# Accumulating transfers in place of x1 loads, residual adds and beta adds in a GNN and expert kernel

## The chip, the cores and the metric

The kernel runs on one core of one Trainium2 chip. The metric is the device time of one execution in microseconds (us). The engines are named as in the profile: PE (TensorE matmul), PEld (its weight loads), DVE (VectorE), ACT (ScalarE), POOL (GpSimd) and SP (SyncE). A q behind a name is that engine's own queue of DMA issues and register work.

## What is computed

x has 8 batches (B) of 1024 tokens (N) with 128 features (D), in float32.

```python
x = x + gnn(layernorm(x), adj, nodemask, ...)   # x1: 5 layers, A.T @ (h @ W_l) and a GRU cell
x = x + ffn(layernorm(x), ...)                  # 2 of 8 experts for a batch, gelu, mixed by weight
# the ffn ends with its own norm of (mixture + its input):
out = (out - mu) * rsqrt(var + 1e-5) * gamma + beta
```

With z = layernorm(x1), the result is x1 + beta + gamma * norm(experts(z) + z). The experts of a batch are chosen from the mean of its z.

## The kernel before

Matmuls with float32 data are made of three products of a rounded part (hi) and a rest (lo); making hi is ACT's work, making lo is DVE's.

**Phase 1** (to about 705 us) runs the GNN over pairs of batches, the two batches (lanes) and their halves (512 tokens) by turns, four slots for each of five layers. The loop over the first three pairs runs the same instructions; the last pair is written out and also splits the experts' weights into `w_split_dram`. At the end of a batch DVE puts x1 into `xbuf[lane]` (L858, `x1_done`) and takes its statistics. GpSimd's `norm_out` then makes z from it (L126, L128, L132), stores z (L369), folds its token blocks to a sum for the router (L370 to L374), adds beta to `xbuf` (L375), stores that to `x1_dram` (L378), waits for both stores and loads the next x into `xbuf` (L381). After lane 1 it normalises the x of the next pair. The x1 of the last two batches (6 and 7) stays in `xbuf[0]` and `xbuf[1]`, and their z goes to `xn[0]` and `xn[1]`.

**Phase 2** starts with the router, a chain of small steps (`dve_step`, `pe_step`, `act_step`). SP fetches the weights of the chosen experts into `w_sel`. Meanwhile GpSimd makes `xn[0]` (L1252) and DVE `xn[1]` (`last_z`, L1487), and GpSimd adds beta to both `xbuf` (L1258). Then, for each batch b, come eight steps u: half h = u // 4, expert k, half of the hidden features f. In each step:

- PE: three matmuls of the first layer for step u + 3 (L1300 to L1302), three of the second for u (L1313 to L1315), and in some steps four transposes (L1279, L1288).
- ACT: gelu (L1378) and g_hi (L1382) for u + 2, at u = 0 and 4 the copy of a mixture yT (L1371), at u = 2 and 6 the rounding of tokens (L1365).
- DVE: g_lo for u + 2 (L1420), at u = 3 and 7 `split_tokens` (L1415), at u = 2 and 6 `add_residual` with statistics (L1432, L105, L110), at u = 1 and 5 `apply_norm` (L1441) of the half before.
- GpSimd, for each half: the product with gamma (`times_gamma`, L1242), the inverse deviation of the next half (L118, and a power, L120), and `add_x` (L1248), which adds x1 with beta from `x_res`, loaded from `x1_dram`.
- SP: gathers of weights for b + 2, stores of finished halves (L1196), loads of x_res (L1199) and z (L1202), in one written order.

Each engine works through its list in order. A half's buffer `res` has four copies (`RES`). The last batch is finished by DVE itself (L1465 with gamma, L1475 `last_sum` with rstd and x1), and its two halves are stored by SP (L1229) behind the last store of batch 6.

Of the kernel before, what the change touches and what calls it, by code (L numbers as in the profile page):

```python
# [5 lines left out]
ALU = mybir.AluOpType  # L6
ACT = mybir.ActivationFunctionType
F32 = mybir.dt.float32
# [5 lines left out]
P = 128  # L14
LN_EPS = 1e-5
TOP_K = 2
# [13 lines left out]
def build_gnn_ffn(nc, x, adj, nodemask, gnn_w, w_ih, w_hh, b_ih, b_hh, Wr, br, W1, b1, W2, b2, gamma, beta, out):  # L30
# [13 lines left out]
    UNITS = 2 * TOP_K * FB  # L44
    CAPACITY = float(-(-B * N * 5 // (4 * E)))
# [4 lines left out]
    x1_dram = nc.dram_tensor("x1_dram", [B, N, D], F32, kind="Internal").ap()  # L50
# [9 lines left out]
    with ExitStack() as whole:  # L60
# [28 lines left out]
        z_loaded = [sem(f"z_loaded{i}") for i in range(3)]  # L89
        zt_done, zt_hi_done, zt_split = sem("zt_done"), sem("zt_hi_done"), sem("zt_split")  # L90
# [45 lines left out]
        with ExitStack() as phase1:  # L136
# [90 lines left out]
            with ExitStack() as stage1:  # L227
# [18 lines left out]
                x1z_stored, x_beta_added = sem("x1z_stored"), sem("x_beta_added")  # L246
# [26 lines left out]
                def _(sp):  # L273
# [82 lines left out]
                    pair(PAIRS - 1, True)  # L356

                @block.gpsimd
                def _(pool):
                    def norm_out(p, lane, number):  # L360
# [3 lines left out]
                        detach(pool)  # L364
                        norm_apply(pool, KB, xbuf[lane], z_nat, mv2[lane], rstd, stats_done, number + 1,
# [9 lines left out]
                        nc.gpsimd.tensor_tensor(xbuf[lane][:], xbuf[lane][:], beta_all[:].unsqueeze(1).to_broadcast([P, KB, D]), ALU.add).then_inc(x_beta_added, 1)  # L375
                        pool.wait_ge(x_beta_added, b + 1)
                        detach(pool)
                        pool.dma_start(batch(x1_dram, b), xbuf[lane][:]).then_inc(x1z_stored, 16)  # L378
                        pool.wait_ge(x1z_stored, 32 * b + 32)
                        pool.wait_ge(fold_step, 3 * b + 3)  # L380
                        pool.dma_start(xbuf[lane][:], batch(x, b + 2)).then_inc(xbuf_loaded[lane], 16)  # L381

# [50 lines left out]
                    for n in range(4):  # L433
# [5 lines left out]
                                                rstd_last[lane][:, hblocks(h)], ALU.mult).then_inc(last_step, 1)  # L439

# [647 lines left out]
        with ExitStack() as phase2:  # L1088
# [5 lines left out]
            x_res = [sb(f"x_res{i}", [P, KB, D]) for i in range(2)]  # L1094
# [12 lines left out]
            x_res_loaded = [sem(f"x_res_loaded{i}") for i in range(2)]  # L1107
# [23 lines left out]
            last_out = sem("last_out")  # L1131
# [12 lines left out]
            def residual_x(b):  # L1144

                return x_res[b % 2] if b < STORED else xbuf[b - STORED]

# [6 lines left out]

            def wait_residual_x(eng, b):

                if b < STORED:
                    eng.wait_ge(x_res_loaded[b % 2], 16 * (b // 2 + 1))
                else:
                    eng.wait_ge(x_last_beta, b - STORED + 1)  # L1160
# [21 lines left out]
            def _(sp):  # L1182
# [10 lines left out]
                def store(b, h):  # L1193
                    n = 2 * b + h
                    sp.wait_ge(out_step, 2 * n + 2)
                    sp.dma_start(batch(out, b)[:, hblocks(h), :], half_res(b, h)[:]).then_inc(out_stored[n % RES], 16)  # L1196

                def load_x(b):
                    sp.dma_start(x_res[b % 2][:], batch(x1_dram, b)).then_inc(x_res_loaded[b % 2], 16)  # L1199

# [4 lines left out]
                first = [sp.value_load(top_i[0:1, k:k + 1], min_val=0, max_val=E - 1) for k in range(TOP_K)]  # L1205
                for layer in range(2):
                    for k in range(TOP_K):
                        fetch(0, k, layer, first[k])
# [3 lines left out]
                for b in range(2):  # L1212
                    load_x(b)
                for b in range(B):
                    if b + 2 < B:
                        sp.wait_ge(y_mm, 2 * b + 2)
                        gather(b + 2)
                    if b > 0:
                        store(b - 1, 1)
                        if b + 1 < STORED:  # L1220
                            load_x(b + 1)
# [346 lines left out]
```

## Time and profile before

| what | value |
|---|---|
| median of 3 runs | 848.54 us (848.48 to 848.9) |
| the profiled execution, its own time | 848.31 us |
| its span in the profile | 846.7 us |
| PE busy | 796.1 us, 94% of the span |
| DVE busy | 664.4 us, 78% |
| ACT busy | 459.2 us, 54% |
| POOL busy | 278.9 us, 33% |
| mean granted clock of TensorE | 0.979 |

The profile is of one execution; its rows are in us from the start of the span. Busy shares are averages over both phases, whose limits differ. Matmul ends are modelled, and a DMA issued from POOL shows there as an instruction whose duration is the issue, not the transfer.

### The profile page before, as it was taken

How to read it: one execution, taken by the hardware profiler on the slowest of the kernel's cores; microseconds unless marked ns; L12 is line 12 of the kernel's file. 1: busy time of each engine (PE TensorE's matmuls, PEld its weight loads, DVE VectorE, ACT ScalarE, POOL GpSimd, SP SyncE). 2: the span in 40 equal slices, each digit the busy share in tenths (PEclk: the TensorE clock that was granted, in tenths of full speed). 3: DMA queues.
4: the chain of work that ended last, by engine and by line, in shares of the span. 5: the costliest groups of instructions: out<-in, count | busy, mean ns of one | idle time of the engine just before them, and what ended most of it. 6: DMA issues, size and time to landing. Idle time of an engine off the chain costs nothing. (4 is left out here: it accounts for less than half of the span.)

```text
span 846.7 us, 12236 instructions
## 1 busy us (share of the span) xinstructions
PE 796.1 (94%) x3707; PEld 648.6 (77%) x3707; DVE 664.4 (78%) x1378; ACT 459.2 (54%) x706; POOL 278.9 (33%) x282
## 2 busy tenths in 40 slices
PE   5999999999999999999999999999999997999983
PEld 3777888888778888887788888888888875777762
DVE  6878776778987767789877677878776685899996
ACT  3735444576344445763444458645554343898982
POOL 2454000007773000077730000772000014376776
PEclk9999999999999999999999999999999995999997
DMA  9761223212632132125322321234323003356422
GB/s 298 266 206 69 94 71 108 99 39 69 186 118 93 68 111 87 49 68 186 118 93 68 111 79 57 60 114 149 131 99 93 19 1 118 108 161 187 125 87 63
DMA packets 61519, 91.57 MB, mean 108 GB/s; under 512 B 4578, under 2 KB 38066, under 8 KB 61490
## 3 DMA queue, kind: packets, MB, share of 16 engines
q1 hardware_dynamic: 56578, 76.51, 27.8%
q0 software_dynamic: 4032, 14.68, 5.6%
q8 instruction: 13, 0.21, 0.1%
q10 hardware_dynamic: 880, 0.04, 0.1%
q14 instruction: 16, 0.13, 0.0%
HBM read 74.57 MB, written 16.65 MB: 108 GB/s over the span
## 5 line engine op out<-in xcount | busy, mean ns | idle before, releaser
L466 PE MATMUL ps_agg<-a_mat,nat_hi 128*128 128x512 f32 x608 | 238.1, 392 | 1.7 <-DVE nat_lo L911 1.7
L466 PE MATMUL ps_agg<-a_mat,nat_lo 128*128 128x512 f32 x608 | 236.7, 389 | 0.0
L466 PEld LDWEIGHTS ps_agg<-a_mat,nat_hi 128*128 128x128 f32 x608 | 114.1, 188 | 26.1 <-DVE nat_lo L911 2.5
L466 PEld LDWEIGHTS ps_agg<-a_mat,nat_lo 128*128 128x128 f32 x608 | 114.2, 188 | 23.5
L724 ACT ACTIVATE hT_hi<-hT 128x512 fp32r<-128x512 f32 x62 | 39.2, 632 | 141.5 <-DVE hT L942 141.5
L126 POOL TENSOR_SCALAR rstd<-mv 128x8 f32<-128x8 f32 x12 | 4.9, 405 | 335.9 <-DVE mv L110 334.9
L900 DVE SCALAR_TENSOR_TENSOR cand<-ps_hn,bias_hh,cand 128x512 f32<-128x512 f32 x78 | 58.5, 749 | 70.1 <-ACT cand L691 69.9
L707 ACT ACTIVATE cand<-cand,bias_ih 128x512 f32<-128x512 f32 x78 | 56.6, 725 | 92.9 <-DVE cand L903 92.9
L691 ACT ACTIVATE cand<-ps_r,bias_rz 128x512 f32<-128x512 f32 x78 | 53.6, 688 | 78.8 <-PE ps_r L484 78.2
L952 DVE TENSOR_TENSOR hT_lo<-hT,hT_hi 128x512 fp32r<-128x512 f32 x62 | 47.5, 766 | 39.5 <-ACT hT_hi L724 39.5
L484 PE MATMUL ps_in<-agg_hi,w_cur 128*128 128x512 f32 x160 | 69.5, 435 | 0.0
L484 PE MATMUL ps_r<-hT_hi,w_hhT 128*128 128x512 f32 x160 | 62.6, 391 | 2.5 <-DVE agg_lo L990 2.4
L892 DVE TENSOR_TENSOR agg_lo<-ps_agg,agg_hi 128x512 fp32r<-128x512 f32 x77 | 52.8, 686 | 14.8 <-ACT agg_hi L689 14.3
L484 PE MATMUL ps_z<-hT_hi,w_hhT 128*128 128x512 f32 x160 | 63.1, 394 | 0.0
L484 PE MATMUL ps_z<-agg_hi,w_cur 128*128 128x512 f32 x160 | 62.9, 393 | 0.0
L484 PE MATMUL ps_r<-agg_hi,w_cur 128*128 128x512 f32 x160 | 62.6, 391 | 0.0
L484 PE MATMUL ps_hn<-hT_hi,w_hhT 128*128 128x512 f32 x160 | 62.3, 389 | 0.0
L940 DVE TENSOR_TENSOR gate_z<-gate_z,diff 128x512 f32<-128x512 f32 x78 | 55.3, 709 | 8.2
L937 DVE TENSOR_TENSOR diff<-hT,cand 128x512 f32<-128x512 f32 x78 | 58.3, 747 | 2.9 <-ACT cand L707 2.9
L903 DVE TENSOR_TENSOR cand<-ps_in,cand 128x512 f32<-128x512 f32 x78 | 54.0, 692 | 8.4 <-PE ps_in L484 0.6
L942 DVE TENSOR_TENSOR hT<-cand,gate_z 128x512 f32<-128x512 f32 x78 | 55.7, 714 | 2.7
L454 PE MATMUL ps_t<-ident,hT 128*128 128x128 f32 x320 | 48.9, 275 | 7.7 <-DVE hT L942 6.2
(243 smaller groups left out, 1790.4 us busy)
## 6 DMA issues: line engine op xcount, KB each, us to landing
a_raw<-in_adj_dram SPq DMA_DIRECT2D x50, 512.0 KB, 3.4
w_cur<-wc_dram SPq DMA_DIRECT2D x38, 384.0 KB, 3.7
w_sel<-w_split_dram SPq DMA_DIRECT2D x32, 256.0 KB, 3.4
a_next<-in_adj_dram SPq DMA_DIRECT2D x8, 512.0 KB, 8.4
xbuf<-in_x_dram POOLq DMA_DIRECT2D x8, 512.0 KB, 5.2
w_split_dram<-a_next POOLq DMA_DIRECT2D x8, 512.0 KB, 3.7
out_dram<-res SPq DMA_DIRECT2D x16, 256.0 KB, 2.3
xn<-in_x_dram SPq DMA_DIRECT2D x7, 512.0 KB, 5.3
```

The lines of the kernel that those rows point to most:

```text
L454: tr = nc.tensor.transpose(ps_t[h][:, k * P:(k + 1) * P], hT[lane][:, h * HW + k * P:h * HW + (k + 1) * P], ident[:])
L466: mm = nc.tensor.matmul(ps_agg[h][:], part[lane][:, k, :], a_mat[lane][:, k, half(h)], start=(k == 0 and part is nat_hi), stop=(k == KB - ...
L484: mm = nc.tensor.matmul(ps[:], a, b, start=(n == 0), stop=(n == len(terms) - 1))
L691: nc.scalar.activation(cand[h][:], ps_r[:], ACT.Sigmoid, bias=bias_rz[:, 0:1]).then_inc(r_act, 1)
L707: nc.scalar.activation(cand[h][:], cand[h][:], ACT.Tanh, bias=bias_ih[:, 2:3]).then_inc(n_act, 1)
L892: nc.vector.tensor_tensor(agg_lo[1 - h][:], ps_agg[1 - h][:], exact(agg_hi[1 - h][:]), ALU.subtract).then_inc(agg_split, 1)
L900: nc.vector.scalar_tensor_tensor(cand[h][:], ps_hn[:], bias_hh[:, 2:3], cand[h][:], ALU.add, ALU.mult).then_inc(cand_done, 1)
L903: nc.vector.tensor_tensor(cand[h][:], ps_in[:], cand[h][:], ALU.add).then_inc(pre_done, 1)
L937: nc.vector.tensor_tensor(diff[:], hT[lane][:, half(h)], cand[h][:], ALU.subtract).then_inc(diff_done, 1)
L940: nc.vector.tensor_tensor(gate_z[h][:], gate_z[h][:], diff[:], ALU.mult).then_inc(zd_done, 1)
L942: nc.vector.tensor_tensor(hT[lane][:, half(h)], cand[h][:], gate_z[h][:], ALU.add).then_inc(h_done, 1)
L952: nc.vector.tensor_tensor(hT_lo[lane][:, half(h)], hT[lane][:, half(h)], exact(hT_hi[lane][:, half(h)]), ALU.subtract).then_inc(hT_ready[l ...
```

## The change

x1 is stored to `out` itself, before the norm. Beta is then added to it by an accumulating DMA (the transfer reads its target, adds and writes), and each finished half, already multiplied by gamma, is added by another. So `x1_dram`, `x_res`, its loads, `add_x` and the beta adds on GpSimd are gone; the accumulating transfers are all issued from GpSimd. For batch 7 the accumulating transfer puts beta into `xbuf[1]` in SBUF. Three of the eight blocks of `xn[0]` are made at the end of phase 1 (`EARLY`), the last four of `xn[1]` in steps 0 to 3 of batch 0, and SP issues the first weight fetch before it reads the second expert's number.

```diff
+    EARLY = 3
...
-    x1_dram = nc.dram_tensor("x1_dram", [B, N, D], F32, kind="Internal").ap()
...
+                    sp.wait_ge(x1_done, 4 * (PAIRS - 1) + 2)
+                    sp.dma_start(batch(out, B - 2), xbuf[0][:]).then_inc(x1_last_stored, 16)
...
+                    def add_beta(b):
+
+                        pool.dma_start(batch(out, b), beta_all[:].unsqueeze(1).to_broadcast([P, KB, D]), accum_op=ALU.add).then_inc(beta_added, 16)
...
                     def norm_out(p, lane, number):
 
                         b = 2 * p + lane
                         pool.wait_ge(x1_done, 2 * b + 2)
                         detach(pool)
+                        pool.dma_start(batch(out, b), xbuf[lane][:]).then_inc(x1z_stored, 16)
                         norm_apply(pool, KB, xbuf[lane], z_nat, mv2[lane], rstd, stats_done, number + 1,
                                    norm_step, 2 * number + 1, ln2_done)
...
                         pool.wait_ge(fold_step, 3 * b + 2)
                         nc.gpsimd.tensor_tensor(zsum[:, b, :], z_fold[:, 0, :], z_fold[:, 1, :], ALU.add).then_inc(fold_step, 1)
-                        nc.gpsimd.tensor_tensor(xbuf[lane][:], xbuf[lane][:], beta_all[:].unsqueeze(1).to_broadcast([P, KB, D]), ALU.add).then_inc(x_beta_added, 1)
-                        pool.wait_ge(x_beta_added, b + 1)
-                        detach(pool)
-                        pool.dma_start(batch(x1_dram, b), xbuf[lane][:]).then_inc(x1z_stored, 16)
                         pool.wait_ge(x1z_stored, 32 * b + 32)
                         pool.wait_ge(fold_step, 3 * b + 3)
                         pool.dma_start(xbuf[lane][:], batch(x, b + 2)).then_inc(xbuf_loaded[lane], 16)
+                        add_beta(b)
...
+                    for k in range(EARLY):
+                        nc.gpsimd.tensor_scalar(xn[0][:, k, :], xbuf[0][:, k, :], mv2[0][:, k, 0:1], rstd_last[0][:, k:k + 1],
+                                                ALU.subtract, ALU.mult)
...
-            def residual_x(b):
-
-                return x_res[b % 2] if b < STORED else xbuf[b - STORED]
-
             def wait_tokens(eng, b):
 
                 if b < STORED:
                     eng.wait_ge(z_loaded[b % 3], 16 * (b // 3 + 1))
                 else:
                     eng.wait_ge(z_last_done[b - STORED], 1)
-
-            def wait_residual_x(eng, b):
-
-                if b < STORED:
-                    eng.wait_ge(x_res_loaded[b % 2], 16 * (b // 2 + 1))
-                else:
-                    eng.wait_ge(x_last_beta, b - STORED + 1)
...
-                def store(b, h):
-                    n = 2 * b + h
-                    sp.wait_ge(out_step, 2 * n + 2)
-                    sp.dma_start(batch(out, b)[:, hblocks(h), :], half_res(b, h)[:]).then_inc(out_stored[n % RES], 16)
-
-                def load_x(b):
-                    sp.dma_start(x_res[b % 2][:], batch(x1_dram, b)).then_inc(x_res_loaded[b % 2], 16)
...
                 sp.wait_ge(dve_step, 8)
-                first = [sp.value_load(top_i[0:1, k:k + 1], min_val=0, max_val=E - 1) for k in range(TOP_K)]
-                for layer in range(2):
-                    for k in range(TOP_K):
-                        fetch(0, k, layer, first[k])
+                first = []
+                for k in range(TOP_K):
+                    first.append(sp.value_load(top_i[0:1, k:k + 1], min_val=0, max_val=E - 1))
+                    fetch(0, k, 0, first[k])
+                for k in range(TOP_K):
+                    fetch(0, k, 1, first[k])
                 sp.wait_ge(dve_step, 16)
                 gather(1)
                 load_z(2)
-                for b in range(2):
-                    load_x(b)
-                for b in range(B):
-                    if b + 2 < B:
-                        sp.wait_ge(y_mm, 2 * b + 2)
-                        gather(b + 2)
-                    if b > 0:
-                        store(b - 1, 1)
-                        if b + 1 < STORED:
-                            load_x(b + 1)
+                for b in range(B - 2):
+                    sp.wait_ge(y_mm, 2 * b + 2)
+                    gather(b + 2)
                     if b + 3 < STORED:
                         sp.wait_ge(res_added, 2 * b + 2)
                         load_z(b + 3)
-                    if b < LAST_B:
-                        store(b, 0)
                 for h in range(2):
                     sp.wait_ge(last_out, h + 1)
-                    sp.dma_start(batch(out, LAST_B)[:, hblocks(h), :], half_res(LAST_B, h)[:]).then_inc(out_stored[(2 * LAST_B + h) % RES], 16)
+                    sp.dma_start(batch(out, LAST_B)[:, hblocks(h), :], half_res(LAST_B, h)[:]).then_inc(last_stored, 16)
                 for n in range(RES):
-                    sp.wait_ge(out_stored[n], 16 * (2 * B // RES))
+                    sp.wait_ge(out_stored[n], 16 * (2 * LAST_B // RES + (1 if n < 2 * LAST_B % RES else 0)))
+                sp.wait_ge(last_stored, 32)
...
-                def add_x(b, h):
+                def store(b, h):
+
                     n = 2 * b + h
-                    pool.wait_ge(out_step, 2 * n + 1)
-                    wait_residual_x(pool, b)
-                    nc.gpsimd.tensor_tensor(half_res(b, h)[:], half_res(b, h)[:], residual_x(b)[:, hblocks(h), :], ALU.add).then_inc(out_step, 1)
+                    pool.wait_ge(out_step, n + 1)
+                    if h == 0 and b == 0:
+                        pool.wait_ge(beta_added, 16 * (B - 1))
+                    pool.dma_start(batch(out, b)[:, hblocks(h), :], half_res(b, h)[:], accum_op=ALU.add).then_inc(out_stored[n % RES], 16)
 
                 pool.wait_ge(dve_step, 8)
-                for k in range(KB):
+                for k in range(EARLY, KB):
                     ins = nc.gpsimd.tensor_scalar(xn[0][:, k, :], xbuf[0][:, k, :], mv2[0][:, k, 0:1], rstd_last[0][:, k:k + 1],
                                                   ALU.subtract, ALU.mult)
                 ins.then_inc(z_last_done[0], 1)
                 pool.wait_ge(z_last_done[0], 1)
                 pool.wait_ge(z_last_done[1], 1)
-                for n in range(2):
-                    nc.gpsimd.tensor_tensor(xbuf[n][:], xbuf[n][:], beta_all[:].unsqueeze(1).to_broadcast([P, KB, D]), ALU.add).then_inc(x_last_beta, 1)
+                pool.wait_ge(x1_last_stored, 16)
+                pool.dma_start(batch(out, B - 2), beta_all[:].unsqueeze(1).to_broadcast([P, KB, D]), accum_op=ALU.add).then_inc(beta_added, 16)
+                pool.dma_start(xbuf[1][:], beta_all[:].unsqueeze(1).to_broadcast([P, KB, D]), accum_op=ALU.add).then_inc(x_last_beta, 16)
                 deviations(0, 0)
...
                 for b in range(LAST_B):
                     times_gamma(b, 0)
                     deviations(b, 1)
-                    add_x(b, 0)
+                    store(b, 0)
...
-                    add_x(b, 1)
+                    store(b, 1)
...
                     if not (last and u + 2 >= UNITS):
                         split_activations(*ahead(b, u, 2))
+                    if b == 0 and u < KB - 4:
+                        ins = last_z(range(4 + u, 5 + u))
+                        if 5 + u == KB:
+                            ins.then_inc(z_last_done[1], 1)
...
+                    dve.wait_ge(x_last_beta, 16)
                     for k in range(HK):
                         ins = nc.vector.scalar_tensor_tensor(target[:, k, :], target[:, k, :], rstdb[h][:, k:k + 1],
-                                                             residual_x(LAST_B)[:, h * HK + k, :], ALU.mult, ALU.add)
+                                                             xbuf[1][:, h * HK + k, :], ALU.mult, ALU.add)
                     ins.then_inc(last_out, 1)
...
                 dve.wait_ge(pe_step, 5)
                 step_done(nc.vector.tensor_copy(wd_T[:], ps_t8[0:E, C:C + B]), 23)
                 step_done(nc.vector.tensor_copy(top_w_all[:], ps_bc[:, 0:C]), 24)
+                split_activations(0, 0)
                 dve.wait_ge(pe_step, 6)
                 step_done(nc.vector.tensor_copy(b2_mix[:], ps_sel[:, FB * C:FB * C + B]), 25)
-                last_z(range(4, KB)).then_inc(z_last_done[1], 1)
-                split_activations(0, 0)
                 split_activations(0, 1)
```

## Rows read from the trace of the kernel before

**Rows 1.** The page's head.
```profile
span 846.7 us, 12236 instructions
```

**Rows 2.** Waits of PE from 190 to 262 us: total, times, longest.
```profile
PE ps_t L454 <- DVE hT L942: 1.9, 1, 1.9
PE ps_agg L466 <- DVE nat_lo L911: 0.8, 1, 0.8
```

**Rows 3.** Timelines of DVE and POOL, 229 to 236 us: start, duration, instructions.
```profile
229.26 1.70 DVE L937 TENSOR_TENSOR diff<-hT,cand 128x512 f32<-128x512 f32 x1
233.71 2.05 DVE L952 TENSOR_TENSOR hT_lo<-hT,hT_hi 128x512 fp32r<-128x512 f32 x1 [0.76 <-ACT hT_hi L724]
...
229.10 1.30 POOL L370 TENSOR_TENSOR z_fold<-z_nat 128x512 f32<-128x512 f32 x1
232.37 2.84 POOL L375 TENSOR_TENSOR xbuf<-xbuf,beta_all 128x1024 f32<-128x1024 f32 x1
```

**Rows 4.** Busy time by engine in one steady half batch.
```profile
753.94:761.21 7.27, 6.63 (x34) 5.22 (x33) 7.08 (x20) 6.50 (x11) 5.16 (x5) 1.00 0.66 184
```
The columns are: stretch and length, then busy time (and instructions) of PE, PEld, DVE, ACT and POOL, PE's granted clock, DMA share, GB/s.

**Rows 5.** The chain that ended last, around 759 us: start, duration, what.
```profile
759.35 0.35 issue
759.70 0.85 DVE res L1441 x3
```

**Rows 6.** Timelines of DVE and POOL, 758 to 762 us.
```profile
758.47 2.08 DVE L1441 TENSOR_SCALAR res<-res,mvb,rstdb 128x128 f32<-128x128 f32 x4
760.47 0.74 DVE L1420 SCALAR_TENSOR_TENSOR g_lo<-act_out,top_w_all,g_hi 128x512 fp32r<-128x512 f32 x1
...
758.10 1.59 POOL L1248 TENSOR_TENSOR res<-res,x_res 128x512 f32<-128x512 f32 x1
760.63 1.74 POOL L1242 TENSOR_TENSOR res<-res,gamma_all 128x512 f32<-128x512 f32 x1 [0.94 <-DVE res L1441]
```

**Rows 7.** Timeline of ACT: the first, fourth and fifteenth copy of a mixture, of sixteen.
```profile
728.13 0.67 ACT L1371 ACTIVATE yT<-ps_y,b_mix 128x512 f32<-128x512 f32 x1
...
747.68 0.67 ACT L1371 ACTIVATE yT<-ps_y,b_mix 128x512 f32<-128x512 f32 x1
...
828.23 0.67 ACT L1371 ACTIVATE yT<-ps_y,b_mix 128x512 f32<-128x512 f32 x1
```

**Rows 8.** Timelines at the opening of batch 0, 717 to 726 us.
```profile
717.60 1.11 DVE L1487 TENSOR_SCALAR xn<-xbuf,mv,rstd_last 128x128 f32<-128x128 f32 x4
718.63 7.66 DVE L1420 SCALAR_TENSOR_TENSOR g_lo<-act_out,top_w_all,g_hi 128x512 fp32r<-128x512 f32 x5
...
718.66 0.63 PE L1300 MATMUL ps_l<-a_mat,w_sel 128*128 128x512 f32 x1
...
718.87 5.55 POOL L1258 TENSOR_TENSOR xbuf<-xbuf,beta_all 128x1024 f32<-128x1024 f32 x2 [3.68 <-DVE xn L1487]
...
725.11 0.47 PE L1313 MATMUL ps_y<-g_hi,w_sel 128*128 128x512 f32 x1 [0.78 <-DVE g_lo L1420]
```

**Rows 9.** Timelines of DVE and POOL around a DMA issued from POOL.
```profile
212.53 0.69 DVE L940 TENSOR_TENSOR gate_z<-gate_z,diff 128x512 f32<-128x512 f32 x1
...
212.57 0.90 POOL L378 DMA_DIRECT2D x_dram<-xbuf  x1 [0.69 <-POOL xbuf L375]
```

**Rows 10.** Timeline of POOL and SP after the router's choice.
```profile
708.85 6.34 POOL L1252 TENSOR_SCALAR xn<-xbuf,mv,rstd_last 128x128 f32<-128x128 f32 x8 [5.80 <-DVE top_i L1503]
...
710.29 5.17 SPq L1185 DMA_DIRECT2D w_sel<-w_split_dram  x8
```

**Rows 11.** DMA issues by tile: KB each, median us to landing.
```profile
z_dram<-z_nat POOLq DMA_DIRECT2D x6, 512.0 KB, 3.9
```

**Rows 12.** Timeline of the end.
```profile
838.72 3.40 POOL L1248 TENSOR_TENSOR res<-res,xbuf 128x512 f32<-128x512 f32 x1
838.81 2.18 DVE L1475 SCALAR_TENSOR_TENSOR res<-res,rstdb,xbuf 128x128 f32<-128x128 f32 x8
842.56 1.09 SPq L1229 DMA_DIRECT2D out_dram<-res  x2
```

More of the change, by code:

```diff
@@ L89, in build_gnn_ffn @@
         z_loaded = [sem(f"z_loaded{i}") for i in range(3)]
+        beta_added, x1_last_stored = sem("beta_added"), sem("x1_last_stored")
         zt_done, zt_hi_done, zt_split = sem("zt_done"), sem("zt_hi_done"), sem("zt_split")
@@ L245, in build_gnn_ffn @@
                 x1_done, ln2_done, fold_step = sem("x1_done"), sem("ln2_done"), sem("fold_step")
-                x1z_stored, x_beta_added = sem("x1z_stored"), sem("x_beta_added")
+                x1z_stored = sem("x1z_stored")
                 we_loaded = [sem(f"we_loaded{r}") for r in range(2)]
@@ L1093, in build_gnn_ffn @@
             z_tok.append(sb("z_tok2", [P, KB, D]))
-            x_res = [sb(f"x_res{i}", [P, KB, D]) for i in range(2)]
             act_out = [sb(f"act_out{i}", [P, HW]) for i in range(4)]
@@ L1106, in build_gnn_ffn @@
             expert_row = sb("expert_row", [1, C], U32)
-            x_res_loaded = [sem(f"x_res_loaded{i}") for i in range(2)]
             logit_max, total, inv_total = (sb(n, [B, 3]) for n in ("logit_max", "total", "inv_total"))
@@ L1130, in build_gnn_ffn @@
             out_step, rstd_step, rstd_done, out_normed = (sem(n) for n in ("out_step", "rstd_step", "rstd_done", "out_normed"))
-            last_out = sem("last_out")
+            last_out, last_stored = sem("last_out"), sem("last_stored")
             out_stored = [sem(f"out_stored{n}") for n in range(RES)]
```

## Prediction, written before the changed kernel was run

> **What bounds the kernel now.** I read the page first for the span, then the second part of the kernel (phase 2, the expert layers, from about 706 us) by stretches, then the chain that ended last, and only then the engines' own timelines where the chain named one. The profiled execution took 848.31 us, 1.61 more than its span [rows 1]; the median of the runs shown is 848.54. My sum is made against 848.31.
>
> Phase 1 (the GNN, up to about 700 us) is TensorE's. Apart from its opening, PE waits there in two places of any size, in the first and second of the three passes of the pair loop: 1.9 us for hT and 0.8 us for nat_lo near 231 and 238 us [rows 2]; the same two rows come back near 401 and 408 us, and the third pass has neither. The timelines say why [rows 3]: VectorE's diff, with both inputs in SBUF, takes 1.70 us where this form takes 0.69 undisturbed [rows 9], and it lies beside GpSimd's first z_fold; hT_lo takes 2.05 us and lies beside GpSimd's add of beta to xbuf (L375, 2.84 us), ending as that ends.
>
> Phase 2 is VectorE's. In a steady stretch of one half batch (7.27 us) DVE is busy 7.08 us, PE 6.63, ACT 6.50 [rows 4]. In the chain there is a piece called "issue" of 0.35 us inside apply_norm (L1441), and the rest of L1441 starts at 759.70 [rows 5]. GpSimd's add_x (L1248) ran from 758.10 for 1.59 us, so it ended at 759.69 [rows 6]: DVE stood until it was over. The four instructions took 2.08 us instead of 1.11, the time of four tensor_scalar of the same shape with GpSimd idle [rows 6, 8]. That is 0.97 us lost in each half. The Trainium skill says the same, with a name for it (SBUF — State Buffer, Who interferes with whom): the two engines share a port pair that is locked for a whole instruction, and the one that issues second blocks.
>
> How fast can a half be without it? ACT's copies of the mixture (L1371) mark the halves [rows 7]: from 728.13 to 747.68 there are three, 6.52 us each, with PE and ACT both nearly full and DVE only building up its backlog; from 747.68 to 828.23 there are eleven, 7.32 us each.
>
> **The change part by part.**
>
> 1. *Phase 1.* The 128x1024 add of beta leaves GpSimd; the store of x1 is issued before the norm, in time in which GpSimd waits for statistics anyway; one DMA issue (add_beta) is added behind the load of x. An issue of 512 KB holds GpSimd 0.90 us and DVE beside it is not slowed: gate_z, two SBUF inputs, 0.69 us at 212.53 [rows 9]. Lane 0 saves the add, about 2.4 us plus 0.7 until the store, and waits for a DMA issued earlier, but pays 0.9 twice more before lane 1's norm; I make lane 1's norm start about 4 us earlier. Its folds then move from 229.10 to about 225, where DVE works on one SBUF input or none (L900, L903, L911, statistics). The hT wait shrinks from 1.87 to about 0.5 (the statistics ahead of diff still delay it) and the nat_lo wait goes: 2.1 us a pass, twice, about 4.0 us. Bounds: 0, if the folds meet another pair of DVE inputs, and 5.4, both waits gone twice. PE is the bound there, so a wait removed is time removed. Earlier GpSimd work that nobody waits for gives nothing more.
>
> 2. *End of phase 1.* Three blocks of xn[0] are put on GpSimd after 703.05 us, about 0.8 us each (eight take 6.34 [rows 10]); they end near 705.5, and the phase began at about 705.6. Cost 0, at most 0.3. SP's store of x1 of batch 6 waits on work done long before: 0.
>
> 3. *Opening of phase 2.* The second value is now read after the first fetch is issued. GpSimd and SP wait for the same step; GpSimd starts at 708.85, SP's first fetch at 710.29 [rows 10], so two values cost about 1.4 us, and PE's first product waits for that fetch; I take 0.6 us, between 0 and 0.7. Then DVE: four blocks of xn[1] (1.11 us) stood ahead of the first g_lo, and the second and third g_lo lay beside GpSimd's two adds of beta (5.55 us): five g_lo took 7.66 us, where one alone takes 0.74 [rows 6, 8]. PE began its fourth first product at 718.66 and its third second product at 725.11 [rows 8], 6.45 us apart. In between lie that product, about 1.0 us at its first matmul's pace (0.63 us, where later ones take 0.47 and less), and four products with four transposes, which is half of a half batch's matmuls: at most 6.52 / 2 = 3.26 us [rows 7]. So 4.25 us of work, and 2.2 us of waiting that goes when the adds are gone and the blocks lie in later gaps, since ACT had each g_hi ready long before DVE came to it. With the fetch 2.8. The four blocks in steps 0 to 3 cost DVE 0.28 us each where it has no residual work yet: 0 on the path. GpSimd now waits for the last of them (about 722), and behind that wait stand two beta DMAs and the first deviations, wanted only near 731: hidden.
>
> 4. *Steady halves.* add_x (1.59 us) is replaced by an accumulating store issued at the same place, right after the power, so beside apply_norm. DVE's work falls to 7.27 - 0.97 = 6.30 us a half, under the 6.52 that ACT and PE together need. I take 6.6, since DVE is then close behind ACT. Over eleven halves: 11 x (7.32 - 6.6) = 7.9 us. Ends: 6.5 and 7.32. The price of an accumulating issue for 256 KB is in no row; the nearest is 0.90 us for 512 KB [rows 9], so 0.45 to 0.9, and double that if source and target each want descriptors, 0.9 to 1.8, about the 1.6 us that GpSimd then has free before the next gamma. The gamma product stays; it starts at 760.63, just after DVE's next g_lo, and GpSimd is the one who waits (1.74 us) [rows 6]. SP loses its stores and x_res loads, so gathers are issued no later. A res buffer must be stored before its reuse four halves on: 26 us for a path that uses about 15 with the transfer; a plain 512 KB store lands in 3.9 us [rows 11], and even three times that fits.
>
> 5. *Tail.* GpSimd's last add_x waited for DVE's last_sum and ran 3.40 us to 842.12; only then did SP come to the last stores, issued at 842.56 and 843.1 [rows 12]. Now SP waits for last_out alone: DVE ends at 840.99, so the last issue falls from 843.1 to about 841.05. Of this 2.05 I take 2.0. The last accumulating store is issued at about 838.8 and may take up to twice 3.9 us: 846.6, which would leave the tail as it is. Likelier 4 to 5, hidden.
>
> Sum: 4.0 + 2.8 + 7.9 + 2.0 = 16.7 us; 848.31 - 16.7 = **831.6 us**.
>
> **Rivals.**
>
> *The store takes the place of the add (0.15).* GpSimd's descriptor work may hold what apply_norm needs. Against: the unslowed gate_z [rows 9]; but tensor_scalar is another form, and no row shows that beside an issue. At the full 0.97 us a half the steady gain is gone: 831.6 + 7.9 = 839.5.
>
> *Phase 1 keeps its waits (0.12).* Folds moved by 4 us meet other DVE work, or start where they did: 835.6.
>
> *The accumulating transfers land late (0.05).* They read their target before they write; if that makes 256 KB last 8 us, only the tail suffers, 833.6, beyond 12 us res buffers too: about 838.
>
> *GpSimd becomes the bound: slower (0.06).* Place: the issue of the stores in phase 2. GpSimd's other work is 5.16 - 1.60 = 3.6 us a half [rows 4, 6] plus 0.3 of signals. The other gains are 8.8 us, or 0.63 for each of 14 stores, so from 7.32 - 3.9 + 0.63 = 4.05 us an issue the kernel is slower; at 4.5 us it is about 855. For it: apply_norm runs just then. Against: four times and more the nearest row. The Trainium skill (SBUF — State Buffer, SBUF: two separate sides) speaks for this one: while VectorE is in a two-port mode GpSimd can't write descriptors, with about 3.1 us instead of 0.62 for one transfer. By that figure, as an estimate, an issue would still stay under the 4.05, and the time would be near my forecast.
>
> *It does nothing (0.02):* DVE's stall is only taken over by a wait for g_hi: near 847.
>
> **How the numbers follow.** The forecast itself has 0.60, with its own range 827 to 836: the phase-1 term from 5.4 to 1, the halves from 6.5 to 6.9 us. The phase-1 and late-landing rivals lie within 840, and so does the store rival. The low end, 826, adds what is not in the sum: DVE without backlog in the last half. So 826 to 840 leaves out the last two rivals and the tails, under 2 in 10. A measurement of this kernel tells about 0.2% (1.7 us) from no change. Faster: 0.60 + 0.15 + 0.12 + 0.05 = 0.92; same 0.02; slower 0.06.
>
> **What would show it.** Right: L1441 four at 1.1 us, no "issue" in them, L1371 every 6.5 to 6.7 us, chain through ACT; g_lo at 0.74 from the first; PE's rows for hT near 231 and 401 under 1 us; SP's last store about 1 us after DVE's last. Wrong: L1441 still near 2 us beside the DMA of res; GpSimd issues over 2 us with L1242 late; L1432 waiting for a DMA; a new PE wait in phase 1; a span that ends with an accumulating store.

## The result, and the profile after

The changed kernel takes 830.38 us, the median of 4 runs (830.16 to 831.57); the kernel before took 848.72 on the same chip (4 runs, 848.48 to 849.96). The ratio is 0.978, 95% interval 0.9766 to 0.9795: faster, 18.3 us. The forecast was 831.6, range 826 to 840. The profiled execution took 831.57 us with a span of 830.0; the spans of the other three are 828.6 to 828.9.

The page of the changed kernel, its head [rows 1] and the busy time by engine:

```profile
span 830.0 us, 12205 instructions
...
PE 794.8 (96%) x3707; PEld 649.8 (78%) x3707; DVE 640.6 (77%) x1378; ACT 457.9 (55%) x706; POOL 266.4 (32%) x282
```

Where the time went is read between marks that both kernels have. The first three are DVE's write of x1 (xbuf, L858 before, L866 after) in the first pair and in the last, and the router's first product on PE; the rest are ACT's copies of the mixture, yT(0) to yT(14).

| stretch | before | after | difference | forecast |
|---|---|---|---|---|
| span's start to x1 of the first pair | 190.71 | 192.05 | +1.3 | 0 |
| phase 1: to x1 of the last pair | 507.98 | 501.21 | -6.8 | -4.0 |
| end of phase 1: to the router's first product | 7.26 | 8.46 | +1.2 | 0 |
| router and opening: to yT(0) | 22.18 | 19.96 | -2.2 | -2.8 |
| yT(0) to yT(3) | 19.55 | 19.57 | 0 | 0 |
| yT(3) to yT(14), eleven halves | 80.55 | 72.24 | -8.3 | -7.9 |
| tail: yT(14) to the end | 18.47 | 16.51 | -2.0 | -2.0 |

Before rounding, the differences sum to -16.7. The first line isn't the change's: the mark lies at 190.7 to 192.2 us in the kernel before, e1 and e9, whose phase 1 is the same, and at 190.9 to 192.8 in the changed kernel and its variants. Without it the two profiles are 18.0 us apart, close to the 18.3 of the medians.

**Phase 1.** PE's waits from 190 to 262 us [rows 2]. Neither row of before is left; the one below is in both kernels:

```profile
PE ps_t L462 <- DVE hT_lo L856: 0.4, 1, 0.4
```

DVE and POOL in the same part of a pass [rows 3], start and duration:

```profile
230.00 0.66 DVE L945 TENSOR_TENSOR diff<-hT,cand 128x512 f32<-128x512 f32 x1
230.77 0.69 DVE L948 TENSOR_TENSOR gate_z<-gate_z,diff 128x512 f32<-128x512 f32 x1
231.49 0.69 DVE L950 TENSOR_TENSOR hT<-cand,gate_z 128x512 f32<-128x512 f32 x1
...
225.88 1.31 POOL L378 TENSOR_TENSOR z_fold<-z_nat 128x512 f32<-128x512 f32 x1
230.75 1.63 POOL L365 DMA_DIRECT2D out_dram<-beta_all  x1
```

diff takes 0.66 us instead of 1.70, since the fold that it lay beside now runs 4.6 us earlier, counted from x1 of the first pair. gate_z and hT have two inputs in SBUF and lie beside the accumulating issue of beta: 0.69 us each, undisturbed.

**End of phase 1.** The last reduction on DVE, PE's next product, POOL's last work, and (second part, from the source view of L228: count, duration in ns, start) the drains at the barrier between the phases:

```profile
700.01 0.18 DVE L1092 TENSOR_REDUCE sumT<-ps_agg 128x2 f32<-128x18 f32 x1 [2.97 <-PE ps_agg L666]
...
701.72 0.20 PE L1315 MATMUL ps_l<-Wr_sb,sumT 128*8 128x8 f32 x2 [1.74 <-PEq L228]
...
697.60 2.36 POOL L446 TENSOR_SCALAR xn<-xbuf,mv,rstd_last 128x128 f32<-128x128 f32 x3
...
L228 POOLq DRAIN  x1: 4042/4042/4042, 697.4 to 697.4; - x1
...
L228 DVEq DRAIN  x1: 216/216/216, 700.0 to 700.0; - x1
```

DVE's drain is over at 700.2. POOL's ends at 701.4, 1.5 us after its last block of xn, which ended at 699.96. PE starts at 701.72.

**Opening of phase 2.** POOL and SP after the router's choice [rows 10], and the two products whose distance the forecast used [rows 8]. DVE's FIND_INDEX8, the choice itself, starts at 704.37; SP's first fetch follows by 1.14 us, before by 1.70:

```profile
704.37 0.15 DVE L1492 FIND_INDEX8 top_i<-top,rw 8x8 uint32<-8x8 f32 x1
...
705.51 3.68 SPq L1180 DMA_DIRECT2D w_sel<-w_split_dram  x5
...
713.53 0.75 DVE L1404 SCALAR_TENSOR_TENSOR g_lo<-act_out,top_w_all,g_hi 128x512 fp32r<-128x512 f32 x1 [0.86 <-ACT g_hi L1366]
...
713.85 0.63 PE L1284 MATMUL ps_l<-a_mat,w_sel 128*128 128x512 f32 x1
...
718.75 0.40 PE L1297 MATMUL ps_y<-g_hi,w_sel 128*128 128x512 f32 x1
```

g_lo takes 0.75 us from the first. The two products are 4.90 us apart (6.45 before). PE is no longer idle in between, but slow: its granted clock is 0.50 (1.2 GHz) until 716 us, by the windows of the same stretch (columns as in rows 4; PE's granted clock is the third number from the end):

```profile
709.00:712.00 3.00, 3.00 (x9) 1.56 (x8) 1.05 (x5) 1.42 (x3) 0.00 (x0) 0.50 0.91 315
712.00:715.00 3.00, 3.00 (x8) 2.49 (x9) 1.36 (x3) 2.28 (x4) 0.00 (x0) 0.50 0.79 249
715.00:716.00 1.00, 1.00 (x4) 0.71 (x4) 0.44 (x1) 1.00 (x2) 0.00 (x0) 0.50 0.77 234
716.00:718.00 2.00, 2.00 (x13) 1.66 (x11) 1.58 (x4) 1.67 (x4) 0.00 (x0) 1.00 0.24 70
```

**Steady halves.** One half [rows 4], the place of the former add [rows 6], and ACT's fourth and fifteenth copy of a mixture [rows 7]:

```profile
741.25:747.88 6.63, 6.63 (x33) 5.21 (x32) 6.32 (x20) 6.42 (x12) 4.95 (x4) 1.00 0.80 195
```

```profile
757.11 1.11 DVE L1425 TENSOR_SCALAR res<-res,mvb,rstdb 128x128 f32<-128x128 f32 x4
...
756.51 1.35 POOL L1231 DMA_DIRECT2D out_dram<-res  x1
758.32 1.73 POOL L1223 TENSOR_TENSOR res<-res,gamma_all 128x512 f32<-128x512 f32 x1 [0.45 <-DVE res L1425]
...
741.25 0.67 ACT L1355 ACTIVATE yT<-ps_y,b_mix 128x512 f32<-128x512 f32 x1
...
813.49 0.67 ACT L1355 ACTIVATE yT<-ps_y,b_mix 128x512 f32<-128x512 f32 x1
```

apply_norm takes 1.11 us instead of 2.08, beside an issue that lasts 1.35 us. (813.49 - 741.25) / 11 = 6.57 us a half, before 7.32. PE is busy all of a half; DVE, at 6.32 us, has slack.

**Tail** [rows 12], and below it the transfers from 815 us on (queue, KB each, median us to landing):

```profile
823.58 2.18 DVE L1464 SCALAR_TENSOR_TENSOR res<-res,rstdb,xbuf 128x128 f32<-128x128 f32 x8
...
823.47 1.36 POOL L1231 DMA_DIRECT2D out_dram<-res  x1
...
824.74 1.45 SPq L1209 DMA_DIRECT2D out_dram<-res  x2
...
out_dram<-res POOLq DMA_DIRECT2D x2, 256.0 KB, 4.5
out_dram<-res SPq DMA_DIRECT2D x2, 256.0 KB, 3.9
```

Counted from yT(14), SP's last issue comes 2.6 us earlier than before (12.3 instead of 14.9), but 4.2 us pass from it to the end instead of 3.6. The chain of this page covers 823.40 to 825.76 alone and so says nothing of all this; the windows and the marks do.

### The profile page after: what moved, and what is told of

It is laid out like the page before. It is cut to its first block and busy times, and to the rows that moved or that the text cites. A ratio compares the mean times of both kernels' runs of the same rounds, so it can differ in the third digit from the quotient of the medians.

```text
span 830.0 us, 12205 instructions
## 1 busy us (share of the span) xinstructions
PE 794.8 (96%) x3707; PEld 649.8 (78%) x3707; DVE 640.6 (77%) x1378; ACT 457.9 (55%) x706; POOL 266.4 (32%) x282
## 5 line engine op out<-in xcount | busy, mean ns | idle before, releaser
L372 POOL DMA_DIRECT2D out_dram<-xbuf x6 | 7.9, 1313 | 308.1 <-DVE xbuf L866 308.1
L960 DVE TENSOR_TENSOR hT_lo<-hT,hT_hi 128x512 fp32r<-128x512 f32 x62 | 43.0, 693 | 39.5 <-ACT hT_hi L732 39.5
L900 DVE TENSOR_TENSOR agg_lo<-ps_agg,agg_hi 128x512 fp32r<-128x512 f32 x77 | 52.8, 685 | 14.9 <-ACT agg_hi L697 14.4
L945 DVE TENSOR_TENSOR diff<-hT,cand 128x512 f32<-128x512 f32 x78 | 54.1, 694 | 2.9 <-ACT cand L715 2.9
L1404 DVE SCALAR_TENSOR_TENSOR g_lo<-act_out,top_w_all,g_hi 128x512 fp32r<-128x512 f32 x64 | 46.5, 746 | 9.4 <-ACT g_hi L1366 9.0
```

The lines of the kernel that those rows point to most:

```text
L900: nc.vector.tensor_tensor(agg_lo[1 - h][:], ps_agg[1 - h][:], exact(agg_hi[1 - h][:]), ALU.subtract).then_inc(agg_split, 1)
L945: nc.vector.tensor_tensor(diff[:], hT[lane][:, half(h)], cand[h][:], ALU.subtract).then_inc(diff_done, 1)
L960: nc.vector.tensor_tensor(hT_lo[lane][:, half(h)], hT[lane][:, half(h)], exact(hT_hi[lane][:, half(h)]), ALU.subtract).then_inc(hT_ready[l ...
L1404: nc.vector.scalar_tensor_tensor(g_lo[u % 4][:], act_out[u % 4][:], top_w_all[:, k * B + b:k * B + b + 1], exact(g_hi[u % 4][:]), ALU.mult ...
```

## The experiments

Edits are against the kernel before (e1, e9) or the changed kernel (all others), and every ratio is to the kernel before on the same chip.

### Is it the add beside apply_norm? (e1, e2, e3)

e1_no_add_x, the kernel before with only the adds of step 4 gone:

```diff
 # SP, store(b, h)
-sp.wait_ge(out_step, 2 * n + 2)
+sp.wait_ge(out_step, n + 1)
 # POOL, add_x(b, h)
-pool.wait_ge(out_step, 2 * n + 1)
-wait_residual_x(pool, b)
-nc.gpsimd.tensor_tensor(half_res(b, h)[:], half_res(b, h)[:], residual_x(b)[:, hblocks(h), :], ALU.add).then_inc(out_step, 1)
+pool.wait_ge(out_step, n + 1)
```

> The kernel before without GpSimd's add_x (so the first seven batches come out without x1 and beta); the loads of x_res, SP's order of stores and gathers and the beta adds stay. If the port that add_x shared with apply_norm was the cost, L1371 comes every 6.5 to 6.6 us from the fourth on instead of 7.32 (8.3 us less over eleven halves), the tail falls by about 2 us as well, and the time is about 838.5. If SP's queue, the x_res loads or the in-order stores were the cost, the halves stay at 7.3 and only the tail falls: about 846.5.

Measured: 838.2 us, ratio 0.9861 (0.9844 to 0.9877). Its halves take 72.33 / 11 = 6.58 us. So 8.2 us of the gain are this one instruction's in the halves. The profile is 3.4 us shorter in the tail too (15.06 instead of 18.47), where the last add is gone. It is also 1.8 us shorter from the router's first product to yT(3), a stretch that this edit doesn't touch: PE's clock rose early there, as told below.

e2_add_beside_norm puts a GpSimd add of the same size back, at the old place, into a scratch tile. e3_add_beside_gamma puts the same add one step later, behind the gamma product:

```diff
 pool.wait_ge(out_step, n + 1)                      # store(b, h)
+nc.gpsimd.tensor_tensor(scratch[:], gamma_all[:]..., beta_all[:]..., ALU.add)    # e2
...
 nc.gpsimd.tensor_tensor(half_res(b, h)[:], ..., gamma_all[:]..., ALU.mult)
+nc.gpsimd.tensor_tensor(scratch[:], gamma_all[:]..., beta_all[:]..., ALU.add)    # e3
```

> The changed kernel with one more 128x512 tensor_tensor on GpSimd for each half, into a buffer that nobody reads, ahead of the accumulating store, where add_x was. If the port is the cause, apply_norm's four instructions take 2.0 us again, DVE is the bound at about 7.3 us a half, and the time rises by 7 to 9 us to about 838. If GpSimd has slack enough and only the queue mattered: no change, 830.4.

> The same extra tensor_tensor, but right behind the gamma product, where DVE runs add_residual and statistics, which take one SBUF input or two for a short time only. If what counts is which DVE instruction lies beside it, the rise is under 2 us (830 to 832), mostly from a later inverse deviation. If any SBUF reading work of GpSimd costs DVE its own length, it is 7 to 9 us as in the other place.

Measured: e2 842.26 us, 0.9906 (0.9886 to 0.9926), halves of 7.33 us. e3 831.47 us, 0.9782 (0.9766 to 0.9798), halves of 6.56. The timelines, first of e2, then of e3:

```profile
757.86 2.13 DVE L1428 TENSOR_SCALAR res<-res,mvb,rstdb 128x128 f32<-128x128 f32 x4
...
757.51 1.58 POOL L1231 TENSOR_TENSOR scratch<-gamma_all,beta_all 128x512 f32<-128x512 f32 x1
```

```profile
756.16 1.11 DVE L1428 TENSOR_SCALAR res<-res,mvb,rstdb 128x128 f32<-128x128 f32 x4
...
759.05 1.29 POOL L1226 TENSOR_TENSOR scratch<-gamma_all,beta_all 128x512 f32<-128x512 f32 x1
```

The same work on GpSimd costs 11 us at one place and nothing that can be told at the other. Since it doesn't touch res, no wait for data is in it. What costs is where it lies: DVE's four tensor_scalar take 2.13 us beside the add, 1.11 with the add elsewhere. By the ratios e2 is 10.7 us slower than the changed kernel, where 7 to 9 was expected: its halves give back 8.4 us, and the rest lies behind them, where the add lasts 3.40 us beside DVE's last_sum and holds up the last store on GpSimd.

### What does accumulating cost? (e4)

```diff
-pool.dma_start(batch(out, b)[:, hblocks(h), :], half_res(b, h)[:], accum_op=ALU.add)
+pool.dma_start(batch(out, b)[:, hblocks(h), :], half_res(b, h)[:])
```

> The changed kernel with the 14 stores of finished halves as plain DMAs from GpSimd (they overwrite x1 and beta, so out lacks both for seven batches). Tells the price of accumulating: theory, hidden in the halves (L1355 still every 6.57 us), the issue on GpSimd shorter than 1.35 us, landing under 4.6 us, and at the end at most 1 us less: 829.4 to 830.4. Rival, that accumulation slows the other transfers or DVE: 825 to 828.

Measured: 830.14 us, 0.9766 (0.975 to 0.9782), halves of 72.24 / 11 = 6.57 as in the changed kernel. The issue is shorter and SP's last stores land sooner, here in the stretch from 815 us:

```profile
756.46 0.84 POOL L1231 DMA_DIRECT2D out_dram<-res  x1
...
out_dram<-res POOLq DMA_DIRECT2D x2, 256.0 KB, 2.8
out_dram<-res SPq DMA_DIRECT2D x2, 256.0 KB, 2.5
```

So 14 accumulating issues cost GpSimd 0.51 us more each, and nothing in the halves. They lie in its free time. GpSimd is not the bound, and the transfers are late nowhere but in the tail, which in this profile is 1.3 us shorter (15.2 instead of 16.5); the medians don't resolve that.

### The barrier (e5)

```diff
-    EARLY = 3
+    EARLY = 1
```

> EARLY = 1 in place of 3. GpSimd's last instruction of phase 1 then ends about 1.6 us earlier, its drain of about 1.5 us ends before DVE's last copy, and the router's first product starts 0.3 us after that copy instead of 1.5 us: 1.1 to 1.2 us less, about 829.2. Rival: the drain has nothing to do with it, and seven blocks instead of five beside the router slow DVE's small steps: 0 or up to 1 us more.

Measured: 830.51 us, 0.9777 (0.9764 to 0.979). The time doesn't resolve it; the profile does:

```profile
L228 POOLq DRAIN  x1: 2489/2489/2489, 697.2 to 697.2; - x1
...
699.82 0.18 DVE L1092 TENSOR_REDUCE sumT<-ps_agg 128x2 f32<-128x18 f32 x1 [2.98 <-PE ps_agg L666]
...
700.32 0.20 PE L1315 MATMUL ps_l<-Wr_sb,sumT 128*8 128x8 f32 x2 [0.54 <-PEq L228]
```

With one block instead of three GpSimd's drain ends at 699.7, ahead of DVE's, and PE follows 0.3 us behind the reduction instead of 1.5. The bracket on that product is 0.54 before and in e1, e5, e9 and e11 (one block or none) and 1.74 or 1.75 in all the others (three). The stretch from the last x1 to that product takes 7.2 to 7.3 us in the first five and 8.4 to 8.5 in the other eight.

### The tail (e6)

```diff
 times_gamma(b, 1)
+store(b, 1)
 deviations(b + 1, 1)          # b = 6, the last but one; its store stood here
```

> In the last batch's turn the accumulating store of batch 6, second half, is issued right after its gamma product, ahead of the last inverse deviation. The store lands 2 us earlier, last_sum of the second half still finds its rstd in time, and SP's last plain stores run without it beside them: 0.7 to 1.5 us less, about 829.4. Rival: the last inverse deviation comes 1.4 us later and last_sum waits for it: 0 to 1 us more.

Measured: 830.33 us, 0.977 (0.9757 to 0.9784). In the profile the last accumulating store is issued at 822.02, ahead of the power, SP's last stores land in 2.3 us instead of 3.9, and yT(14) to the end takes 15.3 us instead of 16.5. The medians don't resolve it, but the profiles do: the tail is 15.1 to 15.3 us in the four kernels without an accumulating store that late (e1, e4, e6, e11) and 16.5 to 16.9 in the changed kernel, e3, e5, e7, e8 and e10. So the accumulating store does lie in the way of SP's last two, by about 1.6 us of landing, which the forecast had at nothing.

### Phase 1, the add put back (e7)

```diff
 nc.gpsimd.tensor_tensor(zsum[:, b, :], z_fold[:, 0, :], z_fold[:, 1, :], ALU.add).then_inc(fold_step, 1)
+for h in range(2):
+    nc.gpsimd.tensor_tensor(scratch1[:], xbuf[lane][:, hblocks(h), :], beta_all[:]..., ALU.add)
 pool.wait_ge(x1z_stored, 32 * b + 32)
```

> The changed kernel with GpSimd's 128x1024 add in phase 1 put back after the folds, as two adds of 128x512 into a buffer that nobody reads. If the port is what made PE wait in phase 1, the adds of lane 1 meet DVE's diff, gate_z and hT near 230 us and PE's wait for hT comes back, 1 to 2 us in each of two passes, in all 2 to 5 us more: 832.5 to 835.5. If the gain of 5.4 us in phase 1 came from the shorter queue of DMA waits, nothing changes but GpSimd's times.

Measured: 839.08 us, 0.9865 (0.9845 to 0.9885), and 510.64 us from mark to mark in phase 1, 9.4 more than the changed kernel. The most that was expected was 5. Timelines of DVE, PE and POOL, and PE's clock in windows of the same pass:

```profile
230.78 1.60 DVE L953 TENSOR_TENSOR gate_z<-gate_z,diff 128x512 f32<-128x512 f32 x1
232.41 1.63 DVE L955 TENSOR_TENSOR hT<-cand,gate_z 128x512 f32<-128x512 f32 x1
...
231.47 0.39 PE L497 MATMUL ps_r<-agg_hi,w_cur 128*128 128x512 f32 x1
234.19 0.79 PE L467 MATMUL ps_t<-ident,hT 128*128 128x128 f32 x4 [2.33 <-DVE hT L955]
...
230.09 3.41 POOL L386 TENSOR_TENSOR scratch<-xbuf,beta_all 128x512 f32<-128x512 f32 x2
```

```profile
234.00:235.00 1.00, 0.81 (x5) 0.84 (x6) 0.24 (x2) 0.86 (x2) 0.64 (x1) 0.76 0.00 0
235.00:236.00 1.00, 1.00 (x3) 0.78 (x3) 1.00 (x2) 1.00 (x3) 1.00 (x2) 0.50 0.00 0
236.00:237.00 1.00, 1.00 (x4) 0.74 (x3) 0.90 (x3) 0.32 (x1) 1.00 (x2) 0.50 0.82 225
237.00:238.00 1.00, 1.00 (x4) 0.81 (x3) 1.00 (x2) 0.41 (x1) 0.92 (x2) 0.53 1.04 300
```

The kind is right: gate_z and hT, two inputs in SBUF, take 1.6 us beside the adds instead of 0.69, and PE waits for hT. The nat_lo wait doesn't come back, and the folds lie clear of diff here (0.74 us); so the fold beside diff and the add beside hT_lo, which made the two waits of the kernel before, are read off its rows and not tested by themselves. The size has two parts. From start to start PE loses 234.19 - 231.47 - 0.23 = 2.5 us (0.23 us is the distance of undisturbed matmuls). Then its clock is down at 1.2 GHz for about 3.4 us, which costs another 1.7. That is 4.2 of the 4.4 us that the pass is longer (170.96 against 166.59). The other pass with this wait (2.5 us, near 404) shows the same: 0.50 from 406 to 408. In the profile of the kernel before, whose waits were 1.9 and 0.8, and in those of the changed one the clock stays at 1.00 from 100 us to the end of the last pair's layers. But e1 and e9 run phase 1 of the kernel before unchanged, and there the clock fell once each behind the same wait (e1 near 405 us, e9 near 236). PE's row and a window of e9:

```profile
234.51 0.63 PE L454 MATMUL ps_t<-ident,hT 128*128 128x128 f32 x4 [1.87 <-DVE hT L942]
...
236.00:239.00 3.00, 3.00 (x9) 2.32 (x8) 2.90 (x4) 0.64 (x2) 1.51 (x2) 0.50 0.08 25
```

So the same wait of 1.87 us leaves the clock up in one run and brings it down in another. The pass with the fall took 170.3 us in both instead of 169.8, since the nat_lo wait was absorbed in it.

The Trainium skill bears out the kind (SBUF — State Buffer, Who interferes with whom): a VectorE instruction with two SBUF inputs contends with a GpSimd instruction that reads SBUF. The traces agree both ways: 1.6 us beside GpSimd's adds here, 0.69 us beside its DMA issue in the changed kernel.

### The opening (e8, e9, e10)

e8_blocks_ahead puts the four blocks of xn[1] back ahead of the first g_lo, and that g_lo back behind the copy of b2_mix. e9_no_beta_in_phase2 is the kernel before without GpSimd's two adds of beta. e10_warm puts seven products that nobody reads into PE's gaps in the router:

```diff
+last_z(range(4, KB)).then_inc(z_last_done[1], 1)       # e8, ahead of split_activations(0, 0)
...
-for n in range(2):                                     # e9
-    nc.gpsimd.tensor_tensor(xbuf[n][:], xbuf[n][:], beta_all[:]..., ALU.add).then_inc(x_last_beta, 1)
+pool.sem_inc(x_last_beta, 2)
...
+for _ in range(2):                                     # e10, and 3 and 2 more at two later places
+    nc.tensor.matmul(ps_yt[:], zT_hi[:, 0:P], zT_hi[:, 0:HW], start=True, stop=True)
```

> The four blocks of xn[1] put back ahead of the first g_lo, as before the change, all else as changed. PE wants the first g_lo only at 715.1, and with the blocks ahead it would be there at about 714.4: my reading of the trace now is 0, within 0.3 us. The prediction counted their 1.11 us as part of a wait of 2.2 us that goes: by that 0.5 to 1.1 us more.

> The kernel before without GpSimd's two adds of beta at the opening of phase 2 (the last two batches come out without beta). If they held the second and third g_lo, five g_lo take about 0.75 us each, PE's third second product starts 1.4 to 2.0 us earlier, and the time is 846.5 to 847.3. Rival: the slow start is TensorE's clock and the four blocks, and the time stays 848.5.

> The changed kernel with seven more 128x512 matmuls of PE, in the gaps of the router, into a bank that is written again before it is read. In the changed kernel PE is at the lower clock level from 708 to 716 us. If busy work in the gaps brings the rise to the higher level forward, the three first products take 0.69 us each instead of 1.3 to 1.5 and the opening is 1 to 3 us shorter: 827.5 to 829.4. If the clock does not follow, or the extra matmuls hold back the router: 830.4 to 832.

Measured: e8 832.19 us, 0.9792 (0.9779 to 0.9806), from the router's first product to yT(0) 19.68 us, against 19.96 without the edit. No cost of the blocks at their old place shows in the opening once the adds are gone. Its median is about 1 us higher, but its interval overlaps with that of the changed kernel, so whether it is slower is open. e9: 847.99 us, 0.9976 (0.9967 to 0.9985), so 2.0 us (1.3 to 2.8) from the adds alone, by 11 runs against 15; the expected time was 1.2 to 2.0 us lower. Its one profile shows less in the opening, 21.12 us against 22.18 in that of the kernel before, but its clock rose 2.7 us later there (below). e10: 831.5 us, 0.978 (0.9767 to 0.9793), the opening 20.40. Windows of e10:

```profile
701.90:705.00 3.10, 3.04 (x11) 1.63 (x11) 2.41 (x14) 0.44 (x3) 0.20 (x1) 0.50 0.01 3
...
716.00:717.00 1.00, 1.00 (x3) 0.79 (x3) 0.81 (x2) 0.97 (x2) 0.00 (x0) 0.50 0.34 101
717.00:718.00 1.00, 1.00 (x5) 0.76 (x4) 0.87 (x2) 0.35 (x2) 0.00 (x0) 0.96 0.08 25
```

PE is busy for 5.6 of the 6.5 us from 701.9 to 708.4 now, and its clock rises no sooner than without. The theory that idle PE in the router keeps it slow in the opening fell. In twelve of the thirteen profiles the rise comes 5.8 to 9.0 us after the first expert product (6.3 before, 7.8 after, 9.0 in e9, 8.6 in e10, 5.9 in e3). In e1 it comes after 3.7 us, at 718.6, as this window of it shows:

```profile
718.00:721.00 3.00, 2.60 (x10) 1.34 (x8) 1.84 (x6) 2.54 (x5) 0.39 (x1) 0.90 0.76 247
```

I can see no order by edit, and what sets it stays open. Among the changed kernel and its variants (e2 to e8, e10, e11) it moves the opening by about 1 us: 19.5 to 19.7 us with a rise before 7.3, 19.96 at 7.8, 20.4 to 20.5 from 8.6 on. In the kernels with the beta adds it may move it more, though that is not tested: 22.18 us before, and 19.49 in e1, which has the adds and the blocks at their old places, though its next three halves took 0.9 us longer. So how much of the opening's gain is the edit's can't be read from two profiles alone. At nearly the same rise, 6.2 us, e6 takes 19.58, 2.6 less than the kernel before.

### Together (e11)

e11_together has the edits of e5, e6 and e10.

> The last inverse deviation behind the store, one early block and the warming matmuls together. If the three are independent: 1.1 + 1 + 1 to 3 us less than the changed kernel, 825.5 to 827.5. If they meet (the barrier's gain is taken by a later rise of the clock), 828.5.

Measured: 829.61 us, 0.9756 (0.9742 to 0.977). It is the lowest median, but above both expected times, and its interval overlaps with that of the changed kernel (0.9766 to 0.9795), so it is not shown to be faster. Its profile has the barrier's gain (7.24 us instead of 8.46) and the tail's (15.33 instead of 16.51), and an opening that is 0.5 us longer, its clock having risen after 8.8 us.

## Why the prediction was right, and where it was not

The time came out 1.2 us under the forecast (the gain was 18.3 us instead of 16.7), and the largest term by the mechanism given for it. Three other terms were off: phase 1 gave 2.8 us more, the end of phase 1 1.2 less and the opening 0.6 less, so the small miss of the sum is partly luck. The range 827 to 836 of the forecast proper doesn't follow from the two spreads named for it, which give 829.1 to 837.9; the result lies in both.

1. *Phase 1: mis-sized, 6.8 instead of 4.0, beyond its own bound of 5.4.* Both waits are gone in the two passes named, diff takes 0.66 us and hT_lo 0.69. e7 shows that GpSimd's adds beside two-input instructions of DVE bring a wait for hT back; that the fold and the add made the two waits of before is read off the traces. I had left 0.5 us of the hT wait, and nothing is left of it. And I had taken the waits from their rows, 1.87 and 0.84 us. Those count from the end of the matmul ahead, 0.39 us after its start, while matmuls start every 0.23 us. From start to start before lost 233.10 - 230.84 - 0.23 = 2.03 us and 238.46 - 237.24 - 0.23 = 0.99: 3.0 a pass, of 3.2 measured. The Trainium skill says of such an end (Perfetto Trace Analysis, Tensor Engine Instruction) that the profile computes it from the instruction's size and does not observe it. The rows agree: 0.39 us a matmul, with starts 0.23 us apart. The 0.2 us a pass and 0.3 after the last pass that remain are not placed.

2. *End of phase 1: the step that failed.* "Cost 0, at most 0.3"; it cost 1.2 us. I timed the three blocks against the start of phase 2 and forgot that the barrier waits for GpSimd to drain. The drain ends 1.5 us after GpSimd's last instruction, so the blocks that end at 699.96, as DVE is about to finish, hold the router until 701.7. e5 shows it, and so does the bracket in every other run.

3. *Opening: 2.2 instead of 2.8.* The fetch was right (0.56 of 0.6), and g_lo runs at 0.75 us. The waiting gave 1.6 instead of 2.2. I took PE's work in between from a steady half, 3.26 us at 2.4 GHz, but until 716 PE ran at 1.2 GHz, where matmuls start about every 0.43 us instead of 0.23. Once DVE no longer holds it up, PE's clock is what the opening waits for, and it rose 1.5 us later after the first expert product than in the kernel before. In e6's profile, with the rise at the place of before, the opening gave 2.6. Of the two things that I had named as DVE's delay, the adds count (e9, 2.0 us); the place of the four blocks shows no cost (e8), as far as one profile can tell beside a clock that varies. How the opening's gain divides between the edits and the clock stays open: e1, which touches neither the adds nor the blocks, reached yT(0) 2.7 us sooner than the kernel before, with a clock that rose early.

4. *Steady halves: right, 8.3 instead of 7.9.* The 0.97 us lost beside add_x go (e1, e2, e3), PE and ACT are the bound, and a half takes 6.57 instead of the 6.6 taken. The accumulating issue, bounded at 0.45 to 1.8 us, is 1.35. The rival that the store takes the add's place is out: apply_norm takes 1.11 us beside it. The rival on GpSimd is out: 1.35 us is far from 4.05. By the figure of the Trainium skill cited for it (SBUF — State Buffer, SBUF: two separate sides), as an estimate, a transfer issued beside a two-port instruction would take near 3.1 us. The trace doesn't show such a delay here: the issue takes 1.35 us beside apply_norm and 1.36 in the tail.

5. *Tail: 2.0 as forecast, but by luck, not by its own terms.* SP's last issue came 2.6 us earlier instead of 2.0, and the end followed it 0.6 us later than before, since the stores landed beside the last accumulating one (3.9 us, 2.3 to 2.5 without it: e4, e6).

The rival on phase 1 is out (neither wait is left). Late transfers cost about 1.3 us in the tail and nothing in the halves (e4). The rival by which the change does nothing is out too: a half takes 6.57 us.

## What to carry to other kernels

Where GpSimd's work slows DVE and DVE is the bound, move or remove the GpSimd instruction that lies beside DVE's tensor_scalar or two-input ones, and leave the rest of GpSimd's load alone: the same small add on GpSimd cost 11 us at one place and nothing that could be told at another. Count the cost of a matmul wait from start to start, and look at the clock behind it. Work put into an idle engine just ahead of a barrier must end before the others do by that engine's drain, not merely before the next phase begins.

## What the hardware showed that I had not expected

- GpSimd's drain at a barrier ends about 1.5 us after its last instruction (699.96 to 701.4; in e5 698.2 to 699.7; before 703.05 to 704.5). DVE's takes 0.2 us.
- PE's clock fell to 1.2 GHz for about 3.4 us behind waits of 2.3 and 2.5 us although PE was busy again (e7). Behind the same wait of 1.9 us it fell in one of two passes of e1 and of e9 and in neither pass of the kernel before.
- At the opening PE's clock rose 5.8 to 9.0 us after the first expert product in twelve profiles and 3.7 us after it in one (e1), and no sooner with PE busy in the router (e10).
- An accumulating issue of 256 KB holds GpSimd 1.35 us, a plain one 0.84. In the tail the same 0.52 MB went out in 1056 packets accumulating and 160 plain, and the neighbouring queue's stores landed in 3.9 us instead of 2.5.
